# Graph layer and mixture of experts on one core: picks dealt out between the operations of a piece

### What does this kernel compute?

```python
def _L0_gnn_ref(x, edge_row, edge_col, edge_val, weight, learnable_diag, bias):
    gathered = edge_val[:, None] * x[edge_col]
    e1 = jax.ops.segment_sum(gathered, edge_row, num_segments=N_NODES)
    e2 = e1 * (learnable_diag + 1.0)
    e4 = x - e2
    return e4 @ weight + bias

x = x + _L0_gnn_ref(_layernorm(x, axis=-1), src, dst, edge_weight, ...)
x = x + _L0_ffn_ref(_layernorm(x, axis=-1)[None], ...)[0]
```

### What was edited?

On VectorE, the picks of a piece (12 or 13) were made in two runs, one ahead of `rank_piece` and one ahead of `spread_parts`. Now a piece has 18 turns, and 0.7 picks on average fall to each: one ahead of `rank_piece`, four inside it, one behind it, and one behind each of the twelve products of `spread_parts`. `join_parts` and `append_at` move ahead of `spread_parts`. On TensorE and GpSimd the chunk numbers at which a piece is placed, counted and appended are given anew, by a `picks_by` that is half a piece lower; the two appends of a piece stay next to each other. All operations and their sizes are as before.

```diff
--- before.py
+++ after.py
@@ -58,7 +58,7 @@
     NP1 = NT * C1
     BACK = NPC - PA - 1
     PEND = NP1 - 50
-    LEAD = 8
+    TURNS = 18
 
     AR = (NT + 1) * P
     DUMP = N + 1
@@ -336,16 +336,19 @@
             return n if n < 2 * PA else n + 1
 
         def picks_by(h):
-            return (h + 1) * PEND // (2 * BACK)
+            return h * PEND // (2 * BACK)
+
+        def picks_at(k, n):
+            return (k * TURNS + n + 1) * PEND // (BACK * TURNS)
 
         def place_turn(q, g):
-            return max(0, picks_by(2 * (q - PA)) - LEAD) + 3 * g if q < NPC - 1 else PEND - LEAD + 3 * g
+            return picks_by(2 * (q - PA)) - 2 + 3 * g if q > PA else 3 * g
 
         def count_turn(q, g):
-            return max(0, picks_by(2 * (q - PA - 2)) - LEAD) + 6 + 3 * g
+            return picks_by(2 * (q - PA - 2)) + 3 * g
 
         def append_turn(q):
-            return picks_by(2 * (q - PA + 1) + 1) + 6 if q < NPC - 2 else PEND + 14 + 8 * (q - NPC + 2)
+            return picks_by(2 * (q - PA + 1)) + 11 if q < NPC - 2 else PEND + 14 + 8 * (q - NPC + 2)
 
         LIST_TURN = PEND + 30
         assert append_turn(NPC - 1) < LIST_TURN < NP1 - 8
@@ -1224,24 +1227,30 @@
             def cols(v, q):
                 return v[:, q * PC:(q + 1) * PC]
 
-            def mark_words(q):
+            def mark_words(q, turn):
                 if q >= 2:
                     dve.wait_ge(cum_made, 2 * (q - 1))
                 o = oh_p[:, q % 2, :, :]
                 k = done(dve.tensor_tensor(o, cols(e_word, q).unsqueeze(1).to_broadcast([P, WD, PC]), kb[:, 0:WD, :], ALU.is_equal))
+                turn(2)
                 dve.wait_ge(sort_step, k)
                 dve.tensor_tensor(o, o, cols(e_pw, q).unsqueeze(1).to_broadcast([P, WD, PC]), ALU.mult).then_inc(ohp_made, 1)
 
-            def rank_piece(q):
+            def rank_piece(q, turn):
                 dve.wait_ge(cum_made, 2 * (q + 1))
                 so_far = ps[:, 0:1024].rearrange("p (g x) -> p g x", x=512)[:, :, 0:WD * GW].rearrange("p g (k c) -> p g k c", c=GW)
                 dve.wait_ge(ohp_made, q + 1)
                 dve.tensor_tensor(prod.rearrange("p k (g c) -> p g k c", c=GW), so_far, oh_p[:, q % 2, :, :].rearrange("p k (g c) -> p g k c", c=GW), ALU.mult).then_inc(prod_made, 1)
+                turn(1)
                 if q + 1 < NPC:
-                    mark_words(q + 1)
+                    mark_words(q + 1, turn)
+                else:
+                    turn(2)
+                turn(3)
                 if q >= 2:
                     dve.wait_ge(plg_made, 2 * (q - 1))
                 dve.tensor_tensor(oh_b[:, q % 2, 0:NT, :], cols(e_blk, q).unsqueeze(1).to_broadcast([P, NT, PC]), kb[:, :, :], ALU.is_equal).then_inc(ohb_made, 1)
+                turn(4)
                 dve.wait_ge(prod_made, q + 1)
                 k = done(dve.tensor_reduce(red, prod.rearrange("p k c -> p c k"), AX_X, ALU.add))
                 dve.wait_ge(sort_step, k)
@@ -1255,7 +1264,7 @@
                                            kb2.unsqueeze(1).to_broadcast([P, PC // 2, S, 2]), ALU.is_equal))
                 dve.wait_ge(sort_step, k)
 
-            def spread_parts(q):
+            def spread_parts(q, turn):
                 for g in range(2):
                     if q:
                         dve.wait_ge(plg_made, 2 * q + g - 1)
@@ -1264,7 +1273,9 @@
                         part = planes[:, v, q * PC + c0:q * PC + c0 + GW].rearrange("p (a b) -> p a b", b=2)
                         last = dve.tensor_tensor(pl[:, g, v, :, :, :], oh_s[:, c0 // 2:(c0 + GW) // 2, :, :],
                                                  part.unsqueeze(2).to_broadcast([P, GW // 2, S, 2]), ALU.mult)
-                    last.then_inc(pl_made, 1)
+                        if v == 5:
+                            last.then_inc(pl_made, 1)
+                        turn(6 + 6 * g + v)
 
             def join_parts(q):
                 dve.wait_ge(ev_made, q + 1)
@@ -1303,10 +1314,13 @@
                 for i in range(i0, i1):
                     make_pick(i, i // C1, i % C1)
 
-            mark_words(0)
+            def no_turn(n):
+                pass
+
+            mark_words(0, no_turn)
             for q in range(PA):
-                rank_piece(q)
-                spread_parts(q)
+                rank_piece(q, no_turn)
+                spread_parts(q, no_turn)
                 if q >= 1:
                     join_parts(q - 1)
                     append_at(q - 1)
@@ -1318,8 +1332,8 @@
             append_at(PA - 1)
             dve.wait_ge(pos_made, 2 * PA)
             dve.tensor_scalar(posn[0:NT, 2 * PA + 1:2 * PA + 2], posn[0:NT, 2 * PA:2 * PA + 1], float(C1 * P), None, ALU.max).then_inc(jump_made, 1)
-            rank_piece(PA)
-            spread_parts(PA)
+            rank_piece(PA, no_turn)
+            spread_parts(PA, no_turn)
             list_rows(0, C1)
             dve.wait_ge(list_copied, 2)
             list_cut(0, C1).then_inc(list_used, 1)
@@ -1327,17 +1341,20 @@
             for b in range(LNB):
                 dve.wait_ge(ln_out[b], 16 * len(range(b, NG, LNB)))
 
-            i0 = 0
+
             for k in range(BACK):
                 q = PA + 1 + k
-                first_picks(i0, picks_by(2 * k))
-                rank_piece(q)
-                first_picks(picks_by(2 * k), picks_by(2 * k + 1))
-                i0 = picks_by(2 * k + 1)
-                spread_parts(q)
+
+                def picks_due(n):
+                    first_picks(picks_at(k, n - 1), picks_at(k, n))
+                picks_due(0)
+                rank_piece(q, picks_due)
+                picks_due(5)
                 if k >= 1:
                     join_parts(q - 2)
                     append_at(q - 2)
+                spread_parts(q, picks_due)
+            i0 = picks_at(BACK - 1, TURNS - 1)
             for q in (NPC - 2, NPC - 1):
                 first_picks(i0, i0 + 8)
                 i0 += 8
```

### What does the profiler show before the change?

One profiled execution on the slowest core, in us unless ns is written; L12 is line 12 of the kernel. 1 busy time (PEld: TensorE's weight loads), 2 busy tenths in 40 slices (PEclk: granted clock), 3 DMA queues, 4 the chain that ended last, 5 costly groups with the idle time before them and its releaser, 6 DMA issues. The chain is left out here.

```text
span 3902.2 us, 42831 instructions
## 1 busy us (share of the span) xinstructions
PE 2743.3 (70%) x13057; PEld 2045.2 (52%) x13057; DVE 2157.3 (55%) x5968; ACT 625.0 (16%) x1444; POOL 2402.3 (62%) x2252
## 2 busy tenths in 40 slices
PE   3653665665665676767677666766767679999998
PEld 2442544444444344444444444444444469999997
DVE  7994655656656234334343433334343367777776
ACT  2330100100100011111111111111111122222222
POOL 0112777777777777777777777777777633333333
PEclk8886877877877677877877777877787789999999
DMA  3336222222222344444444444444445333333321
GB/s 96 118 99 231 82 81 75 77 79 73 81 78 74 108 142 136 132 137 131 134 134 136 131 134 133 136 132 137 131 136 153 107 109 94 101 101 105 118 70 42
DMA packets 258685, 439.59 MB, mean 113 GB/s; under 512 B 51014, under 2 KB 180130, under 8 KB 258244
## 3 DMA queue, kind: packets, MB, share of 16 engines
q0 software_dynamic: 105760, 270.63, 24.4%
q1 hardware_dynamic: 152710, 166.24, 13.1%
HBM read 325.85 MB, written 120.43 MB: 114 GB/s over the span
## 5 line engine op out<-in xcount | busy, mean ns | idle before, releaser
L606 POOL DMA_INDIRECT big<-xs_tab,big x1764 | 1805.5, 1024 | 577.6 <-issue 323.5
L966 PE MATMUL ps<-big 128*128 128x256 f32 x3528 | 1376.8, 507 | 913.5 <-DMA big<-xs_tab,big 811.2
L966 PEld LDWEIGHTS ps<-big 128*128 128x128 f32 x3528 | 731.6, 241 | 1372.4 <-issue 1013.7
L1300 DVE TENSOR_SCALAR big<-iota_f,big 128x128 f32<-128x128 f32 x1764 | 487.6, 356 | 26.5 <-PE ps L966 24.0
L594 POOL DMA_INDIRECT tab<-big,idx_app x104 | 212.7, 2045 | 381.9 <-DVE idx_app L1283 233.1
L953 PE MATMUL ps<-big 128*128 128x288 bf16 x1664 | 268.0, 321 | 61.4 <-DVE big L1265 61.4
L1265 DVE TENSOR_TENSOR big<-big 128x768 bf16<-128x768 bf16 x624 | 297.0, 551 | 0.6
L681 POOL DMA_INDIRECT big<-x_dram,big x128 | 135.2, 1056 | 259.0 <-DVE big L1559 136.3
L1125 PE MATMUL ps<-w_hi,hid_hi 128*128 128x256 f32 (+1 forms) x1024 | 290.8, 284 | 0.0
L1125 PE MATMUL ps<-w_hi,hid_lo 128*128 128x256 f32 (+1 forms) x1024 | 288.1, 281 | 0.0
L1125 PE MATMUL ps<-w_lo,hid_hi 128*128 128x256 f32 (+1 forms) x1024 | 287.8, 281 | 0.0
(11 more groups left out here) (188 smaller groups left out, 3479.8 us busy)
## 6 DMA issues: line engine op xcount, KB each, us to landing
big<-xs_tab,big POOLq DMA_INDIRECT x1764, 2.8
buf_dram<-big SPq DMA_DIRECT2D x69, 258.0 KB, 3.2
big<-buf_dram SPq DMA_DIRECT2D x33, 516.0 KB
big<-in_L_ffn_w_dram SPq DMA_DIRECT2D x16, 1024.0 KB, 6.2
xs_tab<-big SPq DMA_DIRECT2D x14, 896.0 KB, 4.0
part_dram<-big SPq DMA_DIRECT2D x98, 128.0 KB
big<-part_dram SPq DMA_DIRECT2D x98, 128.0 KB, 3.1
x_dram<-big SPq DMA_DIRECT2D x98, 128.0 KB, 2.0
```

Of the source, the lines that this page charges most:

```text
L606: pool.indirect_dma_start(out=rows[:, i % RR, :], out_offset=None, in_=xs_tab[:, :], in_offset=bass.IndirectOffsetOnAxis(ap=l_idx[:, c, t: ...
L966: pe.matmul(bank(6 + t % 2, 0, D), pick[:, i % RS, :], rows[:, i % RR, :], start=first, stop=last).then_inc(mm_done, 1)
L1300: dve.tensor_scalar(pick[:, i % RS, :], iota_f[:, :], l_src[:, c, t:t + 1], l_w[:, c, t:t + 1], ALU.is_equal, ALU.mult).then_inc(pick_made, 1)
```

### How fast was the old version?

| what | value |
|---|---|
| median of 3 runs (lowest, highest) | 3905.67 us (3904.18, 3907.02) |
| the profiled execution, its span | 3903.99 us, 3902.2 us |
| busy over the span: PE, DVE, ACT, POOL | 70%, 55%, 16%, 62% |
| POOL busy in each 100 us from 500 to 1300 us | 75.6 to 76.9 us |
| DVE busy in each 100 us from 500 to 1300 us | 58.9 to 65.7 us |
| PE busy in each 100 us from 500 to 1300 us | 57.8 to 64.8 us |

### Did it help?

The edit saved 3.7% of the run time.

The changed kernel takes 3762.22 us (median of 4 runs, 3754.74 to 3764.06) against 3905.4 us for the kernel before: a ratio of 0.963, 95% interval 0.9613 to 0.9646. That is 143 us less. All times compared here are of fast runs.

What follows compares the result with a forecast made beforehand. The prediction took GpSimd to bound the first gather pass and, from 3905 us, took off 35 pieces x 3.0 us = 105 us, predicting 3800 us, range 3760 to 3855, with faster at 0.91.

Steps and rivals of the forecast that it cites:

- GpSimd sets the pace: First gather pass, 500 to 1300 us: GpSimd's fetches, appends, issue gaps and append waits fill the window, 26.7 us a piece.
- 5.1 of the 6.7 us: GpSimd in the first gather pass: fetches and appends lose 6.7 us a piece, one run of twelve products about 5.1.
- 3.0 us a piece: Gain on GpSimd's path in the first gather pass, for 35 pieces: 105 us.
- the discount from 3.7 to 3.0 us: Gain among the twelve products: 1.4 us lost instead of 5.1, but taken as 3.0, allowing for instructions missing the short openings.
- the picks as the openings: Among the twelve products: f32 picks leave free a resource the bf16 products hold; waits become 1.4 us a piece, not 5.1.
- the new places of count, place and append: First gather pass: they keep PE about ten chunks behind the picks where VectorE waits for it; no gain was reckoned.
- The way to slower: GpSimd enters only when VectorE stands still: shut out 8 us a piece instead of 5.8, about 3982 us; slower given 0.05.
- room for the shorter piece: First gather pass: VectorE and TensorE, each some 16 us of work a piece, still have room in a 23.7 us piece.
- The second pass: Second gather pass: forecast to be untouched by the change.

### Why was the prediction right about the cost and only half right about the cure?

**The bound and the cost.** The prediction said that GpSimd sets the pace of the first gather pass and that VectorE's twelve unbroken products shut it out for 5.1 of the 6.7 us it loses a piece. This held. A piece is one of the lots into which the edges are split for the sort; 35 of them are handled in that pass. In the kernel before, 30 GpSimd instructions that began in the products of 30 pieces took 6.11 us on average instead of 0.95. GpSimd's busy time fell by 144.3 us over the kernel, and the kernel by 143 us.

**The main cause of the measured 143 us.** VectorE's twelve products have two SBUF inputs each. When they follow each other unbroken and stand directly behind other work, a GpSimd indirect DMA that begins in them is held until the end of the run: 6.11 us on average in the kernel before. In the changed kernel picks stand between them, one or two products in a row are left, and such a DMA took 1.28 us. That cut GpSimd's loss in the products from 5.2 to 1.3 us a piece, 3.9 of the 4.1 us a piece (143 / 35) that were gained. Two edits show that the unbroken run is the cause, and neither moves a pick: the old kernel with nothing but two more waits of VectorE a piece, each a standstill of about 0.1 us ahead of six products, took 3759.75 us against 3905.2, the same gain; with a wait behind ten of the twelve products instead it took 3751.46 against 3908.7.

**The size.** The forecast was 3.0 us a piece, 105 us. For the products alone it reckoned 5.1 us a piece before and 1.4 after; measured, 154.8 us in 30 pieces and 34.8 us in 27, that is 5.2 and 1.3. The term that was mis-sized is the discount from 3.7 to 3.0 us, made for instructions that would miss the short openings between products. They did not: a fetch is released at the end of each short run, 0.81 us before its own end. Without the discount the same sum gives 35 x 3.7 = 130 us. Another 0.4 us a piece came from the rank marks, also an operation with two SBUF inputs (18.8 us lost in 30 pieces, then 5.8 in 27), which the forecast left out.

**The step that was right, and the one beside it that was missed.** The prediction had the picks as the openings, on the reading that they leave the resource free. They do: picks dealt among the products alone, everything else as before, gave 3781.82 us against 3908.7. But it took the new places of count, place and append, the chunk numbers, as harmless bookkeeping, and they are a second cure. Alone, with VectorE's instructions untouched, they gave 3778.87 us against 3905.2. VectorE then no longer waits for TensorE ahead of the rank product (292.7 us there in 800 us before) but ahead of the products, almost always between the two halves (171.5 us in 600 us). That parts the twelve, and a half that begins behind a standstill lets GpSimd in at the end of every product: nothing in those 28 halves took over 1.32 us. 22 of the 25 first halves still stood directly behind picks and held an instruction for 2.6 to 3.1 us, so the products lost 2.0 us a piece instead of 5.2. The saving in the rank marks also belongs to the chunk numbers: 5.6 us lost in 600 us with them alone, 16.2 with the picks dealt alone. The two cures remove the same loss: 127 us and 126 us alone, 143 us together. With the picks taken out from between the products of the changed kernel and all else kept it still took 3794.17 us, where a sum of the prediction's kind, with no opening between products, gave 3878 to 3898. So part of the hit is luck: the chunk numbers alone, to which the forecast gave no gain, bring the time to 3778.87 us, which is also inside its range of 3760 to 3855.

**The way to slower.** It was that GpSimd gets in only when VectorE stands still, not during a pick, which would have cost 77 us. As to picks it is wrong. The words in it that mattered were "stands still": a standstill of 0.1 us ahead of a run does more than one pick does, for it opens the run between all its products up to the next pick. With picks behind every third product of the changed kernel (3806.76 us), nothing in a run of three behind a wait took over 1.34 us; in those directly behind picks instructions took up to 2.34 us.

**The rest of the argument held.** VectorE and TensorE had room for the shorter piece, 22.2 us instead of 26.7. GpSimd's groups and their gaps still fill its window after the change, so it is still the bound. The second pass did not change.

### What carries over to other kernels?

Where GpSimd's indirect DMAs set the pace, look in the timeline for ones several times longer than their fellows and for what VectorE runs in that time. If it is a run of operations with two SBUF inputs, break it: a wait of VectorE for its own last result, ahead of each six products or behind each product, made the twelve products 0.2 to 1.3 us longer here, on an engine that had slack, and gave GpSimd 4 us a piece. It is worth trying before any rearrangement of work, and after one it tells what the rearrangement really did.

### What did the runs show of the hardware that was not expected?

- The hold outlasts one instruction. Directly behind picks, twelve products of 0.55 us hold a fetch for all twelve. In the kernel before it lasts even past them, through the f32 sum of `join_parts` with two SBUF inputs that follows. One of the pieces, VectorE first, then the append:

```profile
826.15 5.70 DVE L1265 TENSOR_TENSOR big<-big 128x768 bf16<-128x768 bf16 x12
831.78 0.34 DVE L1274 TENSOR_TENSOR big<-big 98x192 f32<-98x192 f32 x1
832.15 0.36 DVE L1276 TENSOR_TENSOR big<-big 98x192 f32<-98x192 f32 x1
...
826.90 6.08 POOL L594 DMA_INDIRECT tab<-big,idx_app  x1 [0.30 <-issue]
```

The append ends at 832.98, so by the 0.81 us it went on at 832.17, and the sum ends at 832.12. In all 30 pieces of 500 to 1300 us that point lies within 0.06 us of the end of the sum. The Trainium skill (SBUF — State Buffer, SBUF: two separate sides) gives the ports that VectorE and GpSimd share to one side "for the whole instruction". The runs behind a standstill agree with that, since nothing in them was held past the end of a product; the runs directly behind picks do not, since one hold lasts over 13 instructions. That it is these ports that are held is not shown here.

- A standstill of 0.09 us ahead of six products is enough to have GpSimd let in between all of them: with such waits alone nothing in the products of 500 to 1100 us took over 1.37 us, where one instruction a piece took 6.11 before.
- A held indirect DMA ends 0.81 us behind the end of what held it, and takes 0.94 to 0.95 us undisturbed. By that difference the hold catches it about 0.13 us after its start. One already past that point ran on beside the products, as in the kernel before this fetch that began 0.46 us ahead of them:

```profile
798.58 0.95 POOL L606 DMA_INDIRECT big<-xs_tab,big  x1 [0.30 <-issue]
799.04 5.71 DVE L1265 TENSOR_TENSOR big<-big 128x768 bf16<-128x768 bf16 x12
```
